# One-hot tiles shared out to ScalarE, and compares in rows of 342 and 513 elements

**Profile.** One profiled execution on the slowest core, in us unless ns is written; L12 is line 12 of the kernel. 1 busy time (PEld: TensorE's weight loads), 2 busy tenths in 40 slices (PEclk: granted clock), 3 DMA queues, 4 the chain that ended last, 5 costly groups with the idle time before them and its releaser, 6 DMA issues. The chain is left out here.

```text
span 8067.0 us, 145303 instructions
## 1 busy us (share of the span) xinstructions
PE 6564.0 (81%) x45919; PEld 3711.8 (46%) x45919; DVE 5527.5 (69%) x9564; ACT 1418.0 (18%) x2340; POOL 5953.1 (74%) x5779
## 2 busy tenths in 40 slices
PE   2699999999499999999859999999957667776676
PEld 1355555555255555555435555555534444444444
DVE  6466666666366666666546666666669899999987
ACT  0011111111111111111101111111113333333332
POOL 3777777776677777777577777777757777777775
PEclk9999998999699989999779899998968888888886
DMA  8344444444244444444234444444424343333342
GB/s 330 84 109 106 109 106 109 109 107 105 51 106 106 107 111 108 108 107 107 71 82 106 111 107 107 107 107 111 107 52 117 112 120 117 117 115 118 116 119 79
DMA packets 1179963, 883.92 MB, mean 110 GB/s; under 512 B 802587, under 2 KB 954846, under 8 KB 1179294
## 3 DMA queue, kind: packets, MB, share of 16 engines
q1 hardware_dynamic: 731246, 318.10, 15.7%
q0 software_dynamic: 185456, 195.90, 13.2%
q10 hardware_dynamic: 262720, 361.38, 12.6%
HBM read 500.40 MB, written 374.35 MB: 108 GB/s over the span
## 5 line engine op out<-in xcount | busy, mean ns | idle before, releaser
L514 POOL DMA_INDIRECT G<-table,idx x5376 | 5535.1, 1030 | 1661.9 <-issue 1648.8
L777 PE MATMUL psN<-oh,pieces 128*64 128x512 bf16 x32928 | 3883.7, 394 | 0.9 <-issue 0.6
L777 PEld LDWEIGHTS psN<-oh,pieces 128*64 128x64 bf16 x32928 | 1867.3, 114 | 1780.0 <-issue 248.7
L1039 DVE TENSOR_SCALAR oh<-away 128x1024 bf16<-128x1024 int16 x5488 | 2115.4, 443 | 192.7 <-PE psN L777 115.2
L1075 DVE TENSOR_TENSOR_SCAN afill<-keep,afill,psV 128x512 f32<-128x512 uint8 x588 | 752.4, 1280 | 963.9 <-PE psV L794 955.3
L609 ACT ACTIVATE psN<-pre 128x512 f32<-128x512 f32 x588 | 354.0, 602 | 2524.8 <-DVE pre L1079 2502.7
L1079 DVE TENSOR_TENSOR pre<-afill,psB 128x512 f32<-128x512 f32 x504 | 346.6, 688 | 654.6 <-PE psB L803 653.6
L803 PEld LDWEIGHTS psB<-ident,G 128*128 128x128 f32 x4032 | 559.1, 215 | 471.1 <-issue 429.5
L613 ACT ACTIVATE So<-psS 128x512 f32<-128x512 f32 x588 | 351.0, 597 | 2361.8 <-PE psS L818 2361.8
L1086 DVE TENSOR_TENSOR_SCAN sT<-keep,sT,psN 128x512 f32<-128x512 uint8 x588 | 746.5, 1270 | 0.0
L794 PE MATMUL psV<-ident,V 128*128 128x128 f32 x2352 | 393.6, 295 | 376.5 <-DMA V<-start_rows 256.9
(11 more groups left out here) (142 smaller groups left out, 3651.7 us busy)
## 6 DMA issues: line engine op xcount, KB each, us to landing
V<-start_rows SPq DMA_DIRECT2D x1176, 128.0 KB
sums<-So ACTq DMA_DIRECT2D x1176, 128.0 KB
numden<-So ACTq DMA_DIRECT2D x392, 256.0 KB
G<-table,idx POOLq DMA_INDIRECT x5376
near<-src_rows SPq DMA_DIRECT2D x112, 512.0 KB
start_rows<-So ACTq DMA_DIRECT2D x32, 1617.0 KB, 12.0
keep<-keep_d SPq DMA_DIRECT2D x224, 224.0 KB
maxima<-big ACTq DMA_DIRECT2D x196, 256.0 KB, 2.7
```

What stands on the lines that cost most here:

```text
L514: pool.indirect_dma_start(out=G[:, g, k, h, :], out_offset=None, in_=table, in_offset=bass.IndirectOffsetOnAxis(ap=idx[:, q, c + 2 * k + h ...
L777: ins = pe.matmul(psD[D * h:D * h + D, :], pieces[:, a, s, :], oh[:, n, h * UE:(h + 1) * UE], start=(a == 0 and s == 0), stop=False, skip_ ...
L1039: ts(oh[:, oh_at(q, a), :], away[:, q, :], float(a), None, ALU.is_equal).then_inc(oh_ready, 1)
```

**Timings so far.**

| engine | busy us | share of the span | instructions |
|---|---|---|---|
| PE | 6564.0 | 81% | 45919 |
| POOL | 5953.1 | 74% | 5779 |
| DVE | 5527.5 | 69% | 9564 |
| ACT | 1418.0 | 18% | 2340 |

**Computes.**

```python
def _L0_gnn_ref(x, edge_index, edge_attr, msg_w, msg_b, upd_w, upd_b):   # three layers
    for l in range(num_layers):
        x_i, x_j = x[dst], x[src]
        m_in = jnp.concatenate([x_i, x_j, edge_attr], axis=1)
        m = jax.nn.relu(m_in @ msg_w[l] + msg_b[l])
        agg = jax.ops.segment_sum(m, dst, num_segments=n)
        x = jax.nn.relu(jnp.concatenate([x, agg], axis=1) @ upd_w[l] + upd_b[l])
    return x

def _L1_gnn_ref(x, edge_index, W1, b1, W2, b2, t):
    msg = jax.nn.relu(x[src]) + EPS
    logits = msg * t
    seg_max = jax.ops.segment_max(logits, dst, num_segments=N)
    e = jnp.exp(logits - seg_max[dst])
    w = e / jax.ops.segment_sum(e, dst, num_segments=N)[dst]
    out = jax.ops.segment_sum(msg * w, dst, num_segments=N) + x
    return jax.nn.relu(out @ W1 + b1) @ W2 + b2

h = jnp.maximum(_layernorm(x), 0.0)
x = x + _L0_gnn_ref(h, edge_index, edge_attr_16, ...)
h = jnp.maximum(_layernorm(x), 0.0)
x = x + _L1_gnn_ref(h, edge_index, ...)
```

**Modification.** Three tiles of each seven (12 of the 49 of a lap in the late stage) are made on ACT: Abs of away minus the tile number, then Relu of one minus that, into the same ring; DVE makes the others with its compare as before. PE waits for the engine that made the tile. The rows grow from 1024 to 1026 elements; the compare reads them as 3 rows of 342 (at a pitch of 344) and writes 2 rows of 513 (at a pitch of 514), and so does the pair on ACT, while the subtraction that makes away now writes the 3 rows of 342 as well. The matmuls read 512 columns of each row, as before.

```diff
 CREDIT = 16
 OH_SLOTS = 14
 PIECES = 3
+NEAR = 2 * (UE + 1)
+assert NEAR % 3 == 0 and NEAR // 2 % 2 == 1
 LATE = (10, 10, 10, 10, 9, 0, 0)
 assert UNITS * 2 * UE >= E and LATE[-1] == 0 and sum(LATE) == LAP * LAP == NT
 assert (LAPS * NT) % OH_SLOTS == 0 and CREDIT > OH_SLOTS and CREDIT > TURN
...
 def oh_at(q, a):
     return (q * NT + a) % OH_SLOTS
+ON_ACT = [a for a in range(NT) if a % LAP in (2, 4, 6)]
+ON_ACT_LATE = [2, 4, 6] + list(range(12, 45, 4))
+def made_by_act(a, late):
+    return a in (ON_ACT_LATE if late else ON_ACT)
+def hots_made(lap, a, late):
+    on_act = ON_ACT_LATE if late else ON_ACT
+    mine = on_act if a in on_act else [c for c in range(NT) if c not in on_act]
+    each, early = len(mine), len(ON_ACT) if a in on_act else NT - len(ON_ACT)
+    first = LAYERS * ALL_LAPS * (early - each) if late else 0
+    return lap * each + (first + mine.index(a) + 1)
 def late_steps(x):
...
         m = sb("m", [P, 2, UE])
         sT = sb("sT", [P, 2, UE])
         idx = sb("idx", [P, LAPS, FETCHED * 2 * K], I32)
-        near = sb("near", [P, 2 * UE], I32)
-        away = sb("away", [P, LAPS, 2 * UE], I16)
-        oh = sb("oh", [P, OH_SLOTS, 2 * UE], BF16)
+        near = sb("near", [P, NEAR], I32)
+        away = sb("away", [P, LAPS, 3, NEAR // 3 + 2], I16)
+        oh = sb("oh", [P, OH_SLOTS, 2, NEAR // 2 + 1], BF16)
+        apart = sb("apart", [P, 2, 3, NEAR // 3 + 2], BF16)
+        lane_i = sb("lane_i", [P, NT], I32)
+        lane_minus = sb("lane_minus", [P, NT])
         pieces = sb("pieces", [P, NT, PIECES, D], BF16)
         wtab = sb("wtab", [D, 3 * D])
         wc = sb("wc", [2 * ED, 2 * D])
...
                 if FIRST_COPY <= q < FIRST_COPY + NG:
                     columns(tab_turned, tab_copied, psN, table_columns, 0, q - FIRST_COPY, tab_mult)
+            def hot(lap, q, a, late=False):
+                n, made, c = lap * NT + a, hots_made(lap, a, late), hots_made(q, a, late) % 2
+                act.wait_ge(away_ready, lap + 1)
+                act.wait_ge(oh_act, made + (CREDIT - 2))
+                nc.scalar.activation(apart[:, c, :, 0:NEAR // 3], away[:, q, :, 0:NEAR // 3], ACT.Abs,
+                                     bias=lane_minus[:, a:a + 1]).then_inc(apart_ready, 1)
+                act.wait_ge(apart_ready, made)
+                act.wait_ge(oh_used, freed(n, OH_SLOTS))
+                nc.scalar.activation(oh[:, oh_at(q, a), :, 0:NEAR // 2], apart[:, c, :, 0:NEAR // 3], ACT.Relu,
+                                     bias=1.0, scale=-1.0).then_inc(oh_act, 1)
+            def hots(t, q, steps, late=False):
+                for a in steps:
+                    if made_by_act(a, late):
+                        hot(t * LAPS + q, q, a, late)
             def round_edges(l):
                 with act.Fori(0, TURNS) as i:
                     for j in range(TURN):
                         w, r = (l * TURNS + i) * TURN + j, j % 2
+                        ti, tj = after(l * TURNS + i, j)
+                        hots(ti, tj // LAP, range(tj % LAP * LAP, tj % LAP * LAP + 3))
                         act.wait_ge(pre_ready, done(w))
                         act.wait_ge(s_ready, freed(w, 1))
                         nc.scalar.activation(psK[:, :], pre[:, r, :], ACT.Relu).then_inc(m_ready, 1)
+                        hots(ti, tj // LAP, range(tj % LAP * LAP + 3, tj % LAP * LAP + LAP))
                         act.wait_ge(s_turned, done(w))
                         store_slot(w, j)
                         rows = So[:, r, 0:2 * K * D].rearrange("p (h k f) -> p k h f", h=2, k=K)
...
                         table_bank(g, a)[:, 0:3 * D * b].rearrange("p (c f) -> p c f", c=b)[:, :, 2 * D:3 * D], ACT.Copy)
                 ins.then_inc(x_kept, 1)
+            act.wait_ge(lanes_ready, 1)
+            hots(0, 0, range(LAP))
             with act.Fori(0, LAYERS - 1) as l:
                 round_edges(l)
                 for s in range(NG + 2):
...
                     if not (last and j == TURN - 1):
                         front(*after(i, j))
                     middle(i, j)
+                    if not (last and j == TURN - 1):
+                        ti, tj = after(i, j)
+                        hots(ti + LAYERS * TURNS, tj // LAP, late_steps(tj % LAP), late=True)
                     if not (first and j == 0):
                         back(*ahead(i, j))
...
                 if s >= 1:
                     make_table(0, s - 1)
-            def pick(t, q, a):
-
-                n = oh_at(q, a)
-                pe.wait_ge(oh_ready, (t * LAPS + q) * NT + a + 1)
+            def pick(t, q, a, late=False):
+                n, lap = oh_at(q, a), t * LAPS + q
+                if made_by_act(a, late):
+                    pe.wait_ge(oh_act, hots_made(lap, a, late) + CREDIT)
+                else:
+                    pe.wait_ge(oh_ready, hots_made(lap, a, late))
                 for s in range(PIECES):
                     for h in range(2):
-                        ins = pe.matmul(psD[D * h:D * h + D, :], pieces[:, a, s, :], oh[:, n, h * UE:(h + 1) * UE],
+                        ins = pe.matmul(psD[D * h:D * h + D, :], pieces[:, a, s, :], oh[:, n, h, 0:UE],
                                         start=(a == 0 and s == 0), stop=False, skip_group_check=True)
                 ins.then_inc(oh_used, 1)
...
             def tiles(a, c0, n):
                 return a[:, c0:c0 + n].unsqueeze(2).broadcast_to([P, n, D])
-            def spread(n, q):
+            def spread(n, q, used):
                 dve.wait_ge(near_loaded, n * 16 + 16)
-                ts(away[:, q, :], near[:, :], node_f[:, 0:1], None, ALU.subtract).then_inc(away_ready, 1)
-
-            def hot(t, q, a):
+                dve.wait_ge(oh_act, used)
+                ts(away[:, q, :, 0:NEAR // 3], near[:, :].rearrange("p (r e) -> p r e", r=3), node_f[:, 0:1], None,
+                   ALU.subtract).then_inc(away_ready, 1)
+            def hot(t, q, a, late=False):
                 n = (t * LAPS + q) * NT + a
+                if made_by_act(a, late):
+                    return
                 if a == 0:
                     dve.wait_ge(away_ready, t * LAPS + q + 1)
                 dve.wait_ge(oh_used, freed(n, OH_SLOTS))
-                ts(oh[:, oh_at(q, a), :], away[:, q, :], float(a), None, ALU.is_equal).then_inc(oh_ready, 1)
+                ts(oh[:, oh_at(q, a), :, 0:NEAR // 2], away[:, q, :, 0:NEAR // 3], float(a), None, ALU.is_equal).then_inc(oh_ready, 1)
             def split(value, ready, count, used, n):
...
```

More of the change, by code:

```diff
@@ L249, in build @@
         oh_used = sem("oh_used")
+        oh_act = sem("oh_act")
+        apart_ready = sem("apart_ready")
+        lanes_ready = sem("lanes_ready")
         residue = sem("residue")
@@ L330, in build @@
         keep_l = keep_d.rearrange("h (l e) -> h l e", e=PAD)
-        rows_l = src_rows.rearrange("(l e) -> l e", e=2 * UE)
+        rows_l = src_rows.rearrange("(l e) -> l e", e=NEAR)
         attr_u = attr.rearrange("c (u e) -> u c e", e=UE)
@@ L486, in _ @@
             pool.iota(node_i[:, :], pattern=[[1, NT]], base=0, channel_multiplier=NT).then_inc(ids_ready, 1)
+            pool.iota(lane_i[:, :], pattern=[[1, NT]], base=0, channel_multiplier=0).then_inc(ids_ready, 1)
             pool.memset(ident[:, :], 0.0).then_inc(ids_ready, 1)
-            pool.wait_ge(ids_ready, 2)
+            pool.wait_ge(ids_ready, 3)
             pool.affine_select(out=ident[:, :], in_=ident[:, :], compare_op=ALU.not_equal, fill=1.0, base=0,
@@ L575, in _ @@
             zeros = So[:, :, :].rearrange("p r f -> p (r f)")[:, 0:ZW].unsqueeze(1)
-            for s in (m_ready, so_ready, logit_ready, pen_ready, exp_ready):
+            for s in (m_ready, so_ready, oh_act, logit_ready, pen_ready, exp_ready):
                 act.sem_inc(s, CREDIT)
@@ L863, in picks @@
                 for a in late_steps(x):
-                    pick(i + LAYERS * TURNS, q, a)
+                    pick(i + LAYERS * TURNS, q, a, late=True)
             def back(i, j):
@@ L937, in _ @@
                                     big[:, 2048:2048 + KEEP_W].bitcast(I32), ALU.is_equal).then_inc(keep_ready, 1)
-            dve.wait_ge(ids_ready, 2)
+            dve.wait_ge(ids_ready, 3)
             step(nc.vector.tensor_copy(node_f[:, :], node_i[:, :]))
+            nc.vector.tensor_scalar(lane_minus[:, :], lane_i[:, :], -1.0, None, ALU.mult).then_inc(lanes_ready, 1)
             dve.wait_ge(last_loaded, 16)
@@ L1053, in split @@
                 tt(third, rest, second, ALU.subtract).then_inc(pieces_ready, 1)
-            spread(0, 0)
+            spread(0, 0, CREDIT)
             for a in range(LAP):
@@ L1091, in round_edges @@
                         if x == 4:
-                            spread(t * LAPS + (q + 1), 1 - q)
+                            spread(t * LAPS + (q + 1), 1 - q, (t * LAPS + q) * len(ON_ACT) + CREDIT)
                 dve.wait_ge(seam_loaded, l * 16 + 16)
@@ L1197, in late_hot @@
                 for a in late_steps(x):
```

(11 more changed lines are left out.)

**Outcome.** New time over old: 1.0393, so slower.

The change makes the kernel slower: 8392.69 us (median of 4, 8385.12 to 8398.45) against 8075.53 us for the kernel before, a ratio of 1.0393 with a 95% interval of 1.0375 to 1.0411.

The account below looks back on a forecast made before the run. The prediction took GpSimd's fetches, held up by DVE's compares, to set the pace in both stages. Savings of 40 us in the edge stage and some 35 us late led from 8075.53 us to 8000 us, between 7800 and 8240 us.

Parts of the forecast that it names:

- ACT's slack: Edge stage: ACT's work summed to 8.4 us of an 8.87 us unit before any waits; gain counted as 40 us.
- GpSimd bounds the edge stage: Edge stage: GpSimd fetches without a pause; 4,032 fetches at 1.25 instead of 1.294 us would save 180 us.
- The compares: DVE's compares in unequal rows: between 0.36 and 0.75 us each, likely 0.6 us, with GpSimd expected to be freed.
- The late stage: Late: DVE's 9.04 us busy a unit becomes 9.5 to 9.7 against 9.97 us; 196 units save some 35 us.
- The way to the other side: Edge stage: ACT holds up Relu, scan and transposes; 9.2 us a unit, 190 us lost, kernel 8230 us; slower: chance 0.37.

**Why the prediction was wrong.**

I forecast a faster kernel, 8000 us within 7800 to 8240 us; it took 8392.69 us.

**The main cause.** In the edge stage ACT's work for one unit, with three one-hot tiles, takes 8.89 us, and PE's takes 7.91 us. ACT works in order, so its Relu, and after it DVE's scan and PE's transposes, come at ACT's pace once its backlog has used up the slack. ACT's timeline after the change (start, us, instruction [idle before it <- releaser]; L655 is the Relu, L660 the copy, L664 the stores, L635 and L639 the pair that makes a tile):

```profile
1232.17 0.58 ACT L655 ACTIVATE psN<-pre 128x512 f32<-128x512 f32 x1
1232.69 1.13 ACT L635 ACTIVATE apart<-away,lane_minus 128x1026 bf16<-128x1026 int16 x1
1233.93 1.06 ACT L639 ACTIVATE oh<-apart 128x1026 bf16<-128x1026 bf16 x1
1234.90 1.13 ACT L635 ACTIVATE apart<-away,lane_minus 128x1026 bf16<-128x1026 int16 x1
1236.14 1.06 ACT L639 ACTIVATE oh<-apart 128x1026 bf16<-128x1026 bf16 x1
1237.10 0.58 ACT L660 ACTIVATE So<-psS 128x512 f32<-128x512 f32 x1
1237.86 0.85 ACTq L664 DMA_DIRECT2D sums<-So  x2
1238.83 1.15 ACT L635 ACTIVATE apart<-away,lane_minus 128x1026 bf16<-128x1026 int16 x1 [1.15 <-issue]
1240.09 1.06 ACT L639 ACTIVATE oh<-apart 128x1026 bf16<-128x1026 bf16 x1
1241.06 0.58 ACT L655 ACTIVATE psN<-pre 128x512 f32<-128x512 f32 x1
```

From the Relu at 1232.17 to the next at 1241.06 ACT waits for no other engine: three pairs take 6.64 us, the copy with the issue of its two stores 1.73 us, the Relu 0.52 us. With one tile less on ACT the three edge passes fell from 5553.7 to 5276.7 us, what they were before the change (5282.0 us); with the new rows and no tile on ACT they were 5292.6 us; with the row shapes of before and ACT's share kept they stayed at 5489.9 us. So the 272 us that the edge stage lost, of 316 us that the trace shows as lost, come from ACT's load. Of these, 253 us lie in the five ordinary units of each lap, the ones that took 7.91 us before, and ACT's share costs them as much with either row shape (255 us with that of before); the two long units of a lap account for the other 18 us, and why they are 65 us shorter with the row shapes of before stays open. The other 44 us lie late.

**The step that failed: ACT's slack.** I summed 8.4 us for ACT (the terms add up to 8.34), held it against the mean unit of the edge stage, 8.87 us by GpSimd's fetches, and so counted a gain of 40 us. Both sides were wrong. The sum set aside all waits and took 1.05 us for an Abs that takes 1.14: the three pairs, 6.3 us in the sum, took 6.64 us with the waits inside them, and the copy and its stores, 1.44 us in the sum, took 1.73 us, since ACT stands idle for 1.15 us where the issues take 0.85. With the Relu it is 8.89 us. And the mean unit is no unit of this kernel: before the change five of a lap's seven took 7.91 us, one about 10 us (PE idle for some 3 us in the chain of the dense unit), and the one after it 12 to 15 us. Against 7.91 us even 8.4 us would have been too much. Over a whole lap ACT's 7 x 8.89 = 62.2 us do fit the lap of 63.2 us (195 units in 1759.6 us), but by its program ACT makes tiles for the next unit only, so it cannot work ahead in the two long units. The groups of the edge stretch after the change, 1000 to 1400 us, show it waiting:

```profile
L541 POOL DMA_INDIRECT G<-table,idx x288 | 272.3, 946 | 126.5 <-issue 86.2 <-DMA idx<-src 40.4
...
L873 PE MATMUL psS<-ident,sT 128*128 128x128 f32 x168 | 33.7, 328 | 36.3 <-DVE sT L1146 36.3
...
L655 ACT ACTIVATE psN<-pre 128x512 f32<-128x512 f32 x42 | 24.7, 588 | 12.9 <-DVE pre L1139 12.9
...
L660 ACT ACTIVATE So<-psS 128x512 f32<-128x512 f32 x42 | 24.4, 582 | 7.0 <-PE psS L873 7.0
```

Relu waits 12.9 us for pre and the copy 7.0 us for PE, some 3 us a lap, while PE waits 36.3 us for the scan.

**GpSimd bounds the edge stage.** I read from its unbroken row of fetches that the edge stage could gain up to 180 us if GpSimd were freed. It was freed: its mean DMA there fell from 990 to 946 ns, and with the new rows alone to 944 ns. Nothing came of it: with the new rows and no tile on ACT the first pass took 1760.8 us against 1759.6 us before, and GpSimd now waited for indices and for PE instead. Its 48 x 1.294 = 62.1 us a lap stood just under PE's lap of 63.2 us. Two engines were near their limit, and only PE's waits would have told which one set the pace. Before the change GpSimd hardly waited (first line, 1000 to 1400 us), and yet PE waited only 17.7 us in 5000 for the fetched rows in G (second line, 700 to 5700 us):

```profile
L514 POOL DMA_INDIRECT G<-table,idx x309 | 305.9, 990 | 94.2 <-issue 93.9 <-PE psN L812 0.3
```

```profile
L803 PE MATMUL psB<-ident,G 128*128 128x128 f32 x3552 | 584.8, 315 | 17.7 <-DMA G<-table,idx 17.7
```

**The compares.** I expected 0.6 us for the unequal rows; they take 0.61 to 0.64 us by busy time, and that term was right. The Trainium skill, "VectorE: DVE Perf Modes" (What auto-detection actually checks), says that an operation with one source takes two ports only where the outermost counts of source and destination are both even or equal; the trace agrees, for the compare with 3 rows in and 2 rows out lost the pace of 0.36 us. "SBUF — State Buffer" of the Trainium skill (Who interferes with whom) says that a DVE operation in a mode with two ports holds the pair that GpSimd needs; the DMAs of the edge stage agree with it: 990 ns on average beside seven fast compares a unit, 971 ns beside four, 944 ns beside none.

**The late stage.** I expected a gain of 35 us; it lost 44 us. That GpSimd bounded it before fits the runs, though no run speeds GpSimd up alone: with a quarter of the compares taken off DVE and their pace kept, the stage stayed at 1949.3 us against 1939.3 us, with GpSimd at 1.460 us a fetch throughout and PE waiting longer for fetched rows (63.5 of 800 us against 25.0). But the change moved the bound to DVE, now 95% busy, because 37 compares of 0.609 us replace 49 of 0.385 us: 22.5 us a lap instead of 18.9. DVE's work of a unit came out as I had summed it, 9.55 us of 9.5 to 9.7 (751.5 us busy in 800 us); what failed here is the expectation that the unit would then be shorter than before: it took 10.17 us (1983.4/195) in place of 9.95, and PE's wait for DVE's scan grew from 203.7 to 254.5 us in 800. With no tile on ACT and DVE making all 49 at the slow pace, the stage took 2176.5 us, so there ACT's share does relieve DVE. GpSimd was freed less than in the edge stage: with no fast compare left its DMAs still took 1097 ns on average late, against 946 ns in the edge stage. What else slows it there was not tried.

**The way to the other side** that I named, ACT holding up Relu and with it the scan and PE, was the right mechanism with too small a price: 9.2 us for the mean unit and 190 us, against 9.49 us (5553.7 us in 585 units) and 272 us. By the passes the mean unit was 9.03 us before. The later units did go at 8.9 us, but beside them the long units stayed long, which the mean hides.

**What to carry to other kernels.**

Before work is moved to an idle engine, hold its new sum for one turn of the pipeline, with the waits between dependent operations and the issue of its DMAs, against the shortest steady interval of the engine that sets the pace, not against the mean of a stage: long intervals are no slack for an engine that cannot work ahead. An engine that never pauses need not be the bound where another is as full; look at whether the other waits for it. Slower operations that free a neighbour can be expected to pay only in a stage where that neighbour sets the pace and the slowed engine has room; here neither stage had both, so no run shows such a gain.

**What the runs showed of the hardware.**

The unit after PE's idle time of some 3 us is slow where PE has all that it needs. The two stretches are the matmuls of that unit and the next unit of the kernel after (us, busy us (instructions) of PE, PEld, DVE, ACT and POOL, granted clock, DMA share, GB/s):

```profile
1197.30:1209.30 12.00, 11.49 (x56) 5.82 (x56) 5.63 (x7) 7.04 (x7) 6.90 (x8) 0.61 0.58 142
1209.30:1217.30 8.00, 8.00 (x63) 4.61 (x61) 5.24 (x7) 5.51 (x7) 6.17 (x7) 1.00 0.42 105
```

PE is busy for 11.49 of 12 us in the first, at a mean granted clock of 0.61, for most of it the lower of the two levels, 1.2 GHz; in the second, of 8 us, it is busy throughout and the clock is 1.00, which is 2.4 GHz. The clock was 1.00 during the dense unit's matmuls, up to 1190 us, and 0.50 when PE took up its work at 1194 us after the wait. So a wait of 3 us once a lap goes with some 4 us more in the unit behind it (about 12 us in place of 7.91), in the kernel before and in this one; that the wait is the cause is read from this order, as no run takes it away. In every second lap, where the loop's body ends, that unit also holds a pause of 2.81 us that the trace puts down to issue, and takes some 15 us. The two long units were nearly the same on either side of the comparison (1935.5 and 1953.8 us over three passes), but they are why the mean unit lies so far from the usual one.
